# Attention and int4 feed-forward block on eight cores: the prologue and the first group in a new order

### What does this kernel compute?

```python
x = x + attn(layernorm(x));  x = x + ffn(layernorm(x))

# attn: 16 heads of 32; a causal window of 128 keys
q, k, v = split(x @ qkv_w + qkv_b)
local = softmax(window(q k^T / sqrt(32))) @ v
# 64 latent rows, each the mean of a chunk of 32 rows; 4 heads of 32
rk, rv = split(pooled(x) @ rkv_w + rkv_b)
lat = softmax(earlier_chunks((x @ rq_w + rq_b) rk^T / sqrt(32))) @ rv
remote = lat @ rout_w + rout_b
gate = sigmoid(local @ gl_w + remote @ gr_w)
attn = (gate * local + (1 - gate) * remote) @ out_w + out_b

# ffn: int4 weights, and a low-rank product of rank 16
scale = max(abs(kernel)) / 7
w = clip(round(kernel / scale), -8, 7) * scale
ffn = x @ w + bias + (x @ a) @ b
```

### What does the change do?

The order of work changes in the prologue and in group 0; the later groups keep theirs.

- TensorE does latent scores and the window scores of group 0 ahead of the turn and the q/k products of group 1, and value products of group 0 follow later, in steps 3 and 5. Group 0 has an order of ring uses of its own.
- The low-rank product leaves the prologue. A is scaled by 1/step ahead of the product, the four products take ring banks in steps 6 and 7 of group 0, and VectorE adds them to the quantised weight straight from PSUM. Before, ScalarE copied them to SBUF and scaled them there.
- The low half of the value weight is made on GpSimd, after a pass of ScalarE that scales the weight in place. It was VectorE's.
- In the prologue ScalarE, not VectorE, rounds group 0's q/k to their high half, and normalises and rounds group 1's rows. ScalarE also issues the last three transfers of the first K stack.
- The scales of q/k and of the second round are handed on ahead of the rest of their computation; the rounds' maxima have banks of their own.
- VectorE writes the new columns of rk_bd with two operations, one of them a product with a mask of heads, instead of four, and rvT with one instead of two (in all groups). The preparation of the out and feed-forward weights is spread over more steps of groups 0 and 1.

```diff
+FIRST = [("ls", 0, 0), ("vt", 0, 0), ("xt", 0, 1), ("xt", 1, 1), ("pool", 0, 1), ("qk", 0, 1), ("kv", 0, 1),
+         ("qk", 1, 1), ("v", 0, 0), ("qk", 2, 1), ("qk", 3, 1), ("v", 1, 0), ("lt", 0, 0), ("rq", 0, 1),
+         ("ab", 0, 0), ("ab", 1, 0), ("lo", 0, 0), ("ab", 2, 0), ("ab", 3, 0)]
...
+        def norm_of_x_by_act(act, g):
+            act.wait_ge(nbias1, 1)
+            for j in range(GT_TILES):
+                act.activation(xin[:, j, :], xin[:, j, :], ACT.Identity, scale=rstd[:, 0, j:j + 1],
+                               bias=nbias[:, j:j + 1]).then_inc(xn1, 1)
+
+            after(act, pool_mm, g)
+            for j in range(GT_TILES):
+                after(act, xn1, GT_TILES * g + j + 1)
+                act.activation(xs[:, j, 0, :], xin[:, j, :], ACT.Copy).then_inc(xhi, 1)
...
             def a_times_b(k):
-                pe.wait_ge(a_copied, 1)
+                pe.wait_ge(a_scaled, 1)
                 pe.wait_ge(b_in, 16 * KC)
+                ring_free(pe, 0, "ab", k)
                 r = slice(HD * k, HD * k + HD)
-                pe.matmul(ab_banks[k][:], a_t[r], b_low[r], start=True, stop=True).then_inc(ab_mm, 1)
+                ring_done(pe.matmul(ring_bank(0, "ab", k)[:], a_t[r], b_low[r], start=True, stop=True), "ab")
...
                     turn_x(g, 0), turn_x(g, 1), pool_rows(g)
                     turn_tops(0), spread_tops(0)
-                    qk(g, 0), qk(g, 1), qk(g, 2)
+                    qk(g, 0), qk(g, 1)
                     turn_tops(1), spread_tops(1)
-                    qk(g, 3)
+                    qk(g, 2)
                     turn_a()
-                    a_times_b(0), a_times_b(1)
-
-                    pe.wait_ge(ab_copied, 1)
-                    a_times_b(2), a_times_b(3)
-                    latent_kv(g), rq(g)
+                    qk(g, 3), latent_kv(g), rq(g)
                     return
                 if g == 0:
 
+                    latent_scores(g), latent_v_turn(g)
                     pe.wait_ge(consts, CONSTS)
-                    pe.wait_ge(ab_copied, KC)
-
-                    between[0](), between[1]()
-                    turn_tops(2)
+                    between = [
+                        lambda: (turn_x(g, 0), turn_x(g, 1), pool_rows(g)),
+                        lambda: (turn_tops(2), qk(g, 0), latent_kv(g)),
+                        lambda: (spread_tops(2), qk(g, 1)),
+                        lambda: (values(g, 0), qk(g, 2)),
+                        lambda: qk(g, 3),
+                        lambda: (values(g, 1), latent_turn(g)),
+                        lambda: (rq(g), a_times_b(0), a_times_b(1)),
+                        lambda: (latent_out(g), a_times_b(2), a_times_b(3)),
+                    ]
                 for s in range(STEPS):
                     scores(g, p, s)
```

ScalarE:

```diff
-                    qk(g, 0), qk(g, 1), qk(g, 2), qk(g, 3)
+                    qk(g, 0), qk_high(g, 0), qk(g, 1), qk_high(g, 1)
                     act.wait_ge(up_done, 2)
-                    high_half(act, "rkv"), high_half(act, "rq"), high_half(act, "v")
+                    high_half(act, "rkv"), high_half(act, "rq")
+                    qk(g, 2), qk_high(g, 2)
                     copy_a()
-                    copy_ab(0), copy_ab(1), copy_ab(2), copy_ab(3)
+                    qk(g, 3), qk_high(g, 3)
+                    high_half(act, "v")
+                    stack_last_k()
+                    act.wait_ge(scales_done, 2)
+                    load_scale(r_rq, s_rq), load_scale(r_rem, s_rem), load_scale(r_gate, s_gate)
+                    rq(g)
                     for n in range(2):
 
                         act.wait_ge(out_in, 32)
                         act.activation(wout[:, 0, n * HALF:n * HALF + HALF], w_out[n], ACT.Abs,
                                        accum_out=out_sum[:, n:n + 1]).then_inc(out_sums, 1)
...
-                    rq(g)
-                    high_half(act, "rout")
-                    act.wait_ge(high_done["rout"], 1)
-                    scale_in_place(act, "rout", 0)
+                    norm_of_x_by_act(act, g + 2)
                     return
...
-            prepared = {(0, 5): [lambda: out_high(0), lambda: out_high(1), scale_ab],
-                        (1, 0): [lambda: ffn_high(0), lambda: ffn_high(1)]}
+            prepared = {(0, 1): [v_in_place], (0, 3): [rout_high, scale_a], (0, 5): [lambda: out_high(0)],
+                        (0, 6): [lambda: out_high(1)], (1, 1): [lambda: ffn_high(0)], (1, 2): [lambda: ffn_high(1)]}
```

GpSimd:

```diff
-            prepared = {(0, 5): [lambda: low_half_on_pool(pool, "out", 0)],
-                        (0, 6): [lambda: low_half_on_pool(pool, "out", 1)],
-                        (1, 0): [lambda: low_half_on_pool(pool, "ffn", 0)],
-                        (1, 1): [lambda: low_half_on_pool(pool, "ffn", 1)]}
+            prepared = {(0, 1): [lambda: low_half_on_pool(pool, "v")], (0, 4): [lambda: low_half_on_pool(pool, "rout")],
+                        (0, 6): [lambda: low_half_on_pool(pool, "out", 0)],
+                        (1, 0): [lambda: low_half_on_pool(pool, "out", 1)],
+                        (1, 2): [lambda: low_half_on_pool(pool, "ffn", 0)],
+                        (1, 3): [lambda: low_half_on_pool(pool, "ffn", 1)]}
```

VectorE:

```diff
+            def quantise_add(k):
 
-            def quantise_add():
-                for n, w in enumerate(w_ffn):
-                    dve.wait_ge(ab_scaled, n + 1)
-                    dve.scalar_tensor_tensor(w, w, ROUND, ab[n], ALU.subtract, ALU.add).then_inc(w_ffn_done, 1)
+                dve.wait_ge(ab_mm, k + 1)
+                w = w_ffn[k // HALF][:, k % HALF]
+                dve.scalar_tensor_tensor(w, w, ROUND, ring_bank(0, "ab", k)[:], ALU.subtract, ALU.add).then_inc(w_ffn_done, 1)
...
                     low_half(dve, "qk", 0)
                     low_half(dve, "qk", 1)
+                    second_maxima()
                     pooled_parts(g)
-                    second_maxima(0, 3)
-                    qk_high(g, 0)
-                    second_maxima(3, 7)
-                    qk_high(g, 1)
+                    gather_tops(1)
+                    second_ups()
+                    second_scales()
+                    low_half(dve, "rkv"), low_half(dve, "rq")
                     stats_x(g)
-                    qk_high(g, 2)
-                    gather_tops(1)
-                    take_tops(1)
-                    second_scales()
-                    qk_high(g, 3)
-                    norm_x(g)
-                    low_half(dve, "rkv"), low_half(dve, "rq"), low_half(dve, "v")
+                    dve.wait_ge(v_row_in, 16)
+                    dve.tensor_scalar(v_bias[:], v_bias[:], col(up, M), None, ALU.mult)
                     latent_kv(g)
                     third_maxima()
+                    gate_weights()
                     dve.wait_ge(consts, CONSTS)
                     return
                 if g == 0:
-                    work[0](), work[1]()
-                    gather_tops(2)
+                    latent_v_turned(g), latent_mask(g)
+                    work = [third_tops,
+                            lambda: (pooled_parts(g), gather_tops(2)),
+                            lambda: (take_tops(2), qk_high(g, 0), latent_kv(g), third_scales()),
+                            lambda: (qk_high(g, 1), stats_x(g), values(g, 0)),
+                            lambda: (quantise_clip(), qk_high(g, 2), latent_invert(g)),
+                            lambda: (quantise_round(), qk_high(g, 3), norm_x(g)),
+                            lambda: values(g, 1),
+                            lambda: (quantise_add(0), quantise_add(1), latent_parts(g))]
                 for s in range(STEPS):
                     combine(g, p, s)
+                    if (g, s) == (1, 0):
+                        quantise_add(2), quantise_add(3)
```

More of the change, by code:

```diff
@@ L197, in preln_block @@
         w_ffn = [x2[:], x2n[:]]
-        ab = [t.bitcast(F32).rearrange("p (k n) -> p k n", n=D) for t in (
-            ys[:].rearrange("p j a d -> p (j a d)"), yT[:].rearrange("p a k t -> p (a k t)"))]
+        b_low = ys[:].rearrange("p j a d -> p (j a d)").bitcast(F32)[:, 0:D]
         flat_loc = loc[:].rearrange("p b c t -> p (b c t)")
-        spare_sizes = (P, P, P, D, GT_TILES * 2 * LAT, P // GROWS, HD, 2, NC * HQ * HD)
+        spare_sizes = (P, P, P, GT_TILES * 2 * LAT, P // GROWS, HD, 2, NC * HQ * HD)
         def spare(n):
             return flat_loc[:, sum(spare_sizes[:n]):sum(spare_sizes[:n + 1])]
[L207 to L210, removed]
+        a_pad, a_t, ones = (spare(n) for n in range(3))
+        zeros = spare(3).rearrange("p (j l) -> p j l", j=GT_TILES)
+        low_rows, same_head, gcol = spare(4), spare(5), spare(6)
+        tiny = spare(7).rearrange("p (c h f) -> p c h f", c=NC, h=HQ)
         qk_max = sb("qk_max", [P, KC], F32)
@@ L295, in preln_block @@
                    "yt": ytr, "gate": gate_mm, "rep": rep_mm, "lt": lt_mm, "ffn": ffn_mm, "lo": lo_mm, "rq": rq_mm,
-                   "out": out_mm}
```

(93 more changed lines are left out.)

70 lines of the change are left out of this document (35 added, 35 removed).

### What did one profiled run look like?

One profiled execution on the slowest core, in us unless ns is written; L12 is line 12 of the kernel. 1 busy time (PEld: TensorE's weight loads), 2 busy tenths in 40 slices (PEclk: granted clock), 3 DMA queues, 4 the chain that ended last, 5 costly groups with the idle time before them and its releaser, 6 DMA issues.

```text
span 445.8 us, 11729 instructions; the slowest of 8 cores (440.2 to 445.8 us)
## 1 busy us (share of the span) xinstructions
PE 396.4 (89%) x4234; PEld 279.7 (63%) x4234; DVE 388.1 (87%) x834; ACT 282.4 (63%) x992; POOL 291.5 (65%) x282
## 2 busy tenths in 40 slices
PE   0475989579989999999999999999999999799785
PEld 0363578347865886588658865787578655655432
DVE  5898869999899999899989998999898969979652
ACT  1544758967886588458845884588548863986311
POOL 3983104655787788578857885778567746856872
PEclk9997678968999999999999999999999999989799
DMA  7988301333025322642258224622342331000201
GB/s 193 291 122 227 103 4 29 79 84 97 13 61 119 120 54 50 148 131 48 50 143 143 44 56 115 160 42 67 97 118 49 73 96 72 2 2 2 94 26 71
DMA packets 45897, 38.95 MB, mean 87 GB/s; under 512 B 29888, under 2 KB 30912, under 8 KB 45840
## 3 DMA queue, kind: packets, MB, share of 16 engines
q1 hardware_dynamic: 43872, 38.03, 34.2%
q0 software_dynamic: 416, 0.17, 0.2%
q10 hardware_dynamic: 1552, 0.01, 0.2%
HBM read 15.64 MB, written 4.19 MB: 44 GB/s over the span
## 4 chain that ended last, share of the span: by engine, by line
PE 76%; DVE 11%; ACT 6%; issue 3%; DMA 2%; POOL 1%; SPq 0%; DVEq 0%; ACTq 0%
PE wide L542 50%; PE ps_pt L573 6%; PE ps_loc L588 6%; PE ps_own L564 3%; PE ps_prev L556 3%; PE wide L744 2%; DMA stage<-L_attn_qkv_w 2%; PE wide L668 1%; DVE prob_t L1481 1%; ACT lat_s L954 1%; DVE prob L1464 1%; DVE qk_max L1301 1%; ACT qk_f L927 1%; ACT prob L899 1%; DVE gate_s L1573 1%
## 5 line engine op out<-in xcount | busy, mean ns | idle before, releaser
L1225 POOL TENSOR_TENSOR prob<-prob,pinv 128x512 f32<-128x512 f32 x64 | 66.8, 1044 | 77.7 <-DVE pinv L1473 77.7
L899 ACT ACTIVATE prob<-prob,ebias 128x128 f32<-128x128 f32 x256 | 99.6, 390 | 2.1
L542 PE MATMUL wide<-xT,wqk 128*128 128x256 f16 x768 | 94.6, 283 | 4.3 <-DVE wqk L397 4.3
L542 PEld LDWEIGHTS wide<-xT,wqk 128*128 128x128 f16 x768 | 77.3, 102 | 15.8 <-DVE wqk L397 4.4
L890 ACT ACTIVATE prob<-ps_prev 128x512 f32<-128x512 f32 x60 | 35.5, 592 | 60.4 <-PE ps_prev L559 60.4
L1157 POOL TENSOR_TENSOR qk_s<-qk_f,qk_s 128x512 f16<-128x512 f32 x32 | 38.3, 1195 | 31.4 <-DVE qk_s L1555 31.4
L1480 DVE TENSOR_TENSOR prob_t<-ps_pt,prev_t 128x512 f32<-128x512 f32 x64 | 43.0, 672 | 17.1 <-PE ps_pt L573 16.7
L1464 DVE COPY_PREDICATED prob<-own_mask,ps_own 128x512 f32<-128x512 int32 x64 | 46.6, 728 | 1.6 <-ACT prob L888 1.5
L899 ACT ACTIVATION_READ_ACCUMULATOR prob<-prob,ebias 128x1 f32 x256 | 47.8, 187 | 0.0
L542 PE MATMUL wide<-wffn,yT 128*128 128x512 f16 x192 | 47.0, 398 | 0.0
L542 PE MATMUL wide<-wv,xT 128*128 128x512 f16 x192 | 46.6, 394 | 0.0
(11 more groups left out here) (238 smaller groups left out, 845.0 us busy)
## 6 DMA issues: line engine op xcount, KB each, us to landing
q_st<-qk_s SPq DMA_DIRECT2D x96, 64.0 KB, 2.0
k_st<-qk_s SPq DMA_DIRECT2D x96, 64.0 KB, 2.0
xin<-L_attn_x SPq DMA_DIRECT2D x8, 512.0 KB, 4.3
stage<-L_attn_x SPq DMA_DIRECT2D x8, 512.0 KB, 4.8
y<-stage SPq DMA_DIRECT2D x16, 256.0 KB, 2.1
stage<-L_attn_qkv_w SPq DMA_DIRECT2D x4, 512.0 KB, 9.0
vals<-L_attn_qkv_w SPq DMA_DIRECT2D x1, 1024.0 KB, 17.3
prob_t<-L_attn_rkv_w SPq DMA_DIRECT2D x1, 512.0 KB, 12.2
```

The lines of the kernel that those rows point to most:

```text
L542: mm = pe.matmul(outp, lhs(a, k), rhs(b, k), start=(t == 0), stop=(t == len(terms) - 1))
L899: ins = act.activation(prob[:, slot(g, s), h, :], prob[:, slot(g, s), h, :], ACT.Exp, scale=r_exp, bias=ebias[:, s % 2, h:h + 1], accum_ou ...
L1225: pool.tensor_tensor(prob[:, slot(g, s)], prob[:, slot(g, s)], pinv[:, s % 2].unsqueeze(2).to_broadcast([P, HQ, P]), ALU.mult).then_inc(no ...
```

### What were the times without the change?

| | before |
|---|---|
| median of 3 runs | 448.43 us |
| profiled execution, its time | 447.61 us |
| profiled execution, span of the slowest core (core 6) | 445.8 us |
| spans of the eight cores | 440.2 to 445.8 us |
| TensorE busy | 396.4 us, 89% of the span |
| VectorE busy | 388.1 us, 87% |
| ScalarE busy | 282.4 us, 63% |
| GpSimd busy | 291.5 us, 65% |
| chain that ended last, by engine | PE 76%, DVE 11%, ACT 6%, issue 3%, DMA 2%, POOL 1% |

### Faster or slower?

Run time went up by 1.5%.

The changed kernel takes 455.26 us, the median of 4 runs (453.45 to 460.74), against 448.25 us for the kernel before. The ratio is 1.0152, with a 95% interval of 1.0115 to 1.019: slower by some 6.8 us. In some executions the cores of a die run at a lower clock and the time is longer (of these four the one of 460.74 us); medians here count such runs, ratios leave them out. The profiled execution took 453.45 us; the page's span is 451.7 us (core 7; 448.3 to 451.7 over the eight cores), where it was 445.8.

What follows compares the result with a forecast made beforehand. The prediction took TensorE to bound the later groups, but not the stretch where the change acts. Waits and clock summed to 10 us saved, less 4 us of new waits: net 6 us, 442.4 us, range 436.0 to 448.0.

Steps and rivals of the forecast that it cites:

- Later groups are bound by TensorE, so time saved ahead stays saved: Later groups: TensorE works 40.00 of 40 us from 150 to 190 us, so time saved ahead of them stays saved.
- The 4.4 us for ScalarE's copy of A: TensorE's waits from 20 to 110 us: the 4.4 us for the copy, which stood behind three weight halves, go.
- about 1.5 us of the waits for the diagonals of the maxima: TensorE's waits from 20 to 110 us: about 1.5 of 2.9 us go, as VectorE gathers the second round without group work between.
- 2.5 of 3.3 us for ScalarE's copy of the turned latent weights: TensorE's waits from 20 to 110 us: about 2.5 us go with out-weight preparation and low-rank scaling spread out or gone.
- the strongest way to a slower kernel: Group 1's start: low-rank products hold all four ring banks until full VectorE adds them; 450.5 us; chance of slower 0.13.
- Fewer gaps lift the clock, 1.6 us: From 30 to 50 us: fewer gaps lift TensorE's granted clock of 0.59, an estimated gain of 1.6 us.
- 4 us of new waits for the K stack: After the last q/k product: TensorE waits for the K stack, then group 1's rows; 4 us, half of 7.75 us idle.
- The rows, which I feared: Group 1's rows: TensorE waits as ScalarE first sums the out weights, then normalises and rounds them; part of the 4 us.
- First scores well ahead of 59.91 us are no gain of that size: Group 0's first scores: matrix work is moved, not removed, so scores well ahead of 59.91 us are no equal gain.

Runs made afterwards that it cites:

- the pair: Changed kernel with feed-forward weights prepared in their old steps and group 0's second values product read in step 5: 445.6 us, ratio 0.9948 to the kernel before.

### Why was the prediction wrong?

I forecast 442.4 us, 6 us faster; the change costs 6.8 us (ratio 1.0152). The main cause of the measured outcome is two placements among the many moves of the change, and together they stand for more than the whole loss: with both undone, and all else of the change kept, the kernel took 445.6 us, 0.5% under the kernel before. They are:

- **The feed-forward weights prepared one step later on ScalarE and two on GpSimd, in group 1.** On ScalarE two passes of 1.15 us stand ahead of the copy of the window scores in each of two steps, and VectorE waits 3.1 us for these copies (0.3 us with the passes back in step 0). TensorE waits 2.3 us for the latent weights (0.2 us with the passes back) and 0.9 for the gate (none). With this alone undone the kernel took 452.3 us; the same delay put into the kernel before raised it from 448.5 to 451.6 us.
- **The second values product of group 0 read by VectorE late, in a bank that the low-rank product needs.** TensorE stood 4.4 us. Its clock fell to 0.50 in the gap, but a low clock in 90 to 100 us is no mark of the change: the median of the cores is 0.67 there, and 0.58 in the kernel before. With the read, as in the kernel before, one step earlier the kernel took 450.5 us, and group 1 started at 93.7 us, not 98.2.

Step by step:

1. *Later groups are bound by TensorE, so time saved ahead stays saved.* From group 2 on this holds: the lateness is 7.2 us at the start of group 2 and 7.2 at that of group 7. **The first step that failed** is that I took group 1 for one of these. The change puts the preparation of the feed-forward weights into other steps of group 1, though it was described as leaving the later groups alone, and I counted the spreading of that work only as a gain for group 0. The way from the second step of group 1 to group 2 took 42.1 us instead of 37.7. With this preparation alone back in its old steps it took 39.3, and the time fell by 2.9 us.

2. *The 4.4 us for ScalarE's copy of A, the low-rank product's left factor, go, and about 1.5 us of the waits for the diagonals of the maxima.* Both went; the second fell from 2.9 to 0.8 us, by 2.1.

3. *2.5 of 3.3 us for ScalarE's copy of the turned latent weights go, as the out weights' preparation is spread out.* The wait is gone in group 0. **The second failed step** is that I took this as net. The low-rank product, moved there, waited 4.4 us in its place. I had named the shared PSUM banks as the strongest way to a slower kernel, but with the wrong holder: the bank was held by the values product ahead of it, not by VectorE's additions. For these TensorE waited 1.3 us once both placements were undone.

4. *Fewer gaps lift the clock, 1.6 us.* This term failed: nothing was lifted. The granted clock was 0.50 in 40 to 50 us (0.59 before), and over the whole span it was 0.950 to 0.962 on the eight cores, where it had been 0.953 to 0.969. On the slowest core it was 1.00 at 84 to 85 us, with TensorE idle since 83.9 us, and 0.50 at 86 to 87. A pair of low-rank matmul instructions took 1.12 us ahead of the wait and 2.04 behind it. The Trainium skill, "TensorE: Matmul & The Clock Gate", says in "What's actually happening" that the gate follows how busy the array has been recently and has two states; by that rule the clock falls when TensorE stands, and the trace agrees with its fall in the 4.4 us gap.

5. *4 us of new waits for the K stack (the keys laid out for the window scores) and group 1's rows.* This term was mis-sized: K stack 2.9 us; 2.4 us for the latent query, ahead of which ScalarE now makes the high half of the value weight (1.99 us) and issues transfers of the K stack (1.88 us); 0.9 and 0.7 us for the latent weights' low halves: 6.9 us. The rows, which I feared, were no wait, and the 2.0 us for which the kernel before waited for them are gone. Idle time from 30 to 50 us stayed at 7.05 us against 7.75.

6. *The value weight's low half on GpSimd* had no term in my sum. It cost TensorE 2.2 us and stretched a cast of VectorE from 0.43 to 2.25 us. With the low half back on VectorE, and ScalarE's pass ahead of it left out, the kernel took 452.5 us; with the two placements above undone as well, 442.85 us, where these two alone gave 445.6. That the last is near the 442.4 I forecast is chance: several terms of the sum were off, to both sides.

7. *First scores well ahead of 59.91 us are no gain of that size.* Right: 12.2 us earlier they were. TensorE did about 10.2 us of moved products in between (turning rows 1.91, pooling 0.61, q/k 4.20, latent keys 0.75, values 2.76 us), and 1.4 us were left at step 4.

What is not settled: how the loss in group 1 divides between ScalarE's passes and GpSimd's, which were only moved together. VectorE's wait of 3.1 us for ScalarE speaks for ScalarE. But GpSimd's pass of 2.13 us also stood ahead of a difference for which VectorE waited 0.6 us, and of the latent weights for which TensorE waited 2.3 us: GpSimd idled only 0.6 us in the 11.5 us up to their end. What the low-rank product costs in group 0 apart from its wait was not run alone either, nor were the new waits for the K stack and the latent query undone. And why the pair brings more than the sum of its parts is open.

### What carries over to other kernels?

When the work of a prologue is spread over the steps of a pipeline, look at whether a piece stands ahead of a short operation that another engine waits for in that step, and read the steps that the change's name doesn't mention too. A product put into a shared ring of banks inherits the lateness of whoever reads the bank's last content: look at when that reader comes, on an engine that is full, and move the read before the product. An earlier first result is no gain until the work that was moved behind it is counted back.

### What did the runs show of the hardware?

- TensorE's clock stayed at 0.50, the 1.2 GHz level, for a whole stretch of 10 us in which the profile has it busy 10.00 of 10 us, after an idle gap of 4.44 us. With the feed-forward weights prepared early, five of the eight cores show such a stretch (0.50, busy 10.00 of 10 us). The Trainium skill's page "TensorE: Matmul & The Clock Gate" gives in "What's actually happening" the full clock as the state of a busy array; as far as the profile's busy time goes, this stretch does not agree, and the measurement decides. What kept the clock low was not isolated.
- A pass of GpSimd over 128x2048 elements took 4.08 us, where VectorE took 2.35 us for the same low half, and a cast of VectorE beside it took 2.25 us instead of 0.43 and ended 0.3 us behind it. The Trainium skill, "SBUF — State Buffer", says in "SBUF: two separate sides" that the two engines share one pair of ports, which a GpSimd operation, or a VectorE operation in a two-port mode or with two SBUF inputs, holds for its whole instruction while the other blocks; the cast agrees. VectorE's masked copy at 59.65 us, which reads the scores from PSUM, next to the same pass, took 0.75 us, hardly more than its usual 0.72.
